# Graph sums with the rows of x held as weights and 512 coefficients streamed, turned back by transposes

### What is the reference?

```python
def _layernorm(x): return (x - mean(x)) / sqrt(var(x) + 1e-5)

# x: 4096 x 128, adj: 4096 x 4096 (0 or 1), fp32
left  = context @ W_common.T @ w_left  + b_left
right = context @ W_common.T @ w_right + b_right
logits = left[:, None] + right[None, :]
logits = where(logits >= 0, logits, 0.2 * logits)
logits = where(adj <= 0, -inf, logits)
x = x + relu(softmax(logits, axis=-1) @ _layernorm(x))
# then a mixture of 8 experts (128 -> 512 -> 128, exact gelu), the best 2 of each row, on _layernorm(x)
x = x + experts(_layernorm(x))
```

### What does the change do?

A block's sum is one product: the 128 columns of `xh` are the weights and the 512 coefficients of `pbuf` move, into one bank of PSUM, with feature down the partitions. Groups alternate between two banks. `xh` loses its 129th column: the denominator's column takes the place of feature 127. ACT copies the 128 x 512 sums to SBUF, PE turns them back with four transposes after block 1 of the next group (`graph_rows`), and VectorE, at block 6 instead of 4, takes the reciprocal of the denominators, sums the other 127 features and writes minus that sum into column 127. Relu reads PSUM instead of SBUF. The columns of the experts' norm weights are turned later in group 2, since their bank is used for the turned sums.

```diff
@@ -44,7 +44,7 @@
 E = 8
 H = 512
 HB = H // P
-DA = D + 1
+F = D - 1
 SLOPE = 0.2
 EPS = 1e-5
 CT = 4
@@ -119,8 +119,7 @@
 
         mring = sb("mask_ring", [P, RING, IT, JC], U8)
         xt = sb("x_rows", [P, T, D])
-        xh_all = sb("x_norm_aug", [P, T, DA + 1])
-        xh = xh_all[:, :, 0:DA]
+        xh = sb("x_norm_and_ones", [P, T, D])
         beta_row = sb("beta_row", [P, 2, GI])
         left_row = sb("left_row", [P, GI])
         wide = sb("wide", [P, 2 * E * H])
@@ -133,7 +132,8 @@
         b2_row = sb("b2_row", [P, E * D])
         minus_b = sb("minus_ln_b_columns", [P, E])
         pbuf = sb("p_buf", [P, DEEP, GI])
-        gsum = sb("graph_sums", [P, IT, DA])
+        gsumT = sb("graph_sums_T", [P, GI])
+        others = sb("sum_of_other_features", [P, IT])
         ident = sb("ident", [P, P])
         warm = sb("warm", [P, 1])
         ones = sb("ones", [P, P])
@@ -216,7 +216,7 @@
 
 
         QT = T // 4
-        flat_xh = xh_all[:].rearrange("p t d -> p (t d)")
+        flat_xh = xh[:].rearrange("p t d -> p (t d)")
         flat_masks = mring[:].rearrange("p a b c -> p (a b c)").bitcast(FP32)
         flat_ring = ring[:].rearrange("p a b c -> p (a b c)")
         res = [flat[:, n * 2 * QT * D:(n + 1) * 2 * QT * D].rearrange("p (k t d) -> p k t d", k=2, t=QT)
@@ -244,7 +244,7 @@
         var_ready, rstd_ready = sem("var_ready"), sem("rstd_ready")
         tested, turned, masked, p_free = (
             sem(n) for n in ("adj_tested", "adj_turned", "masked", "p_free"))
-        sums_free, first_sums = sem("sums_free"), sem("first_sums_done")
+        sums_saved, rows_ps = sem("sums_saved"), sem("graph_rows_ps")
         y_ready, yT_ps, yT_sb, lg_ps, lg_in, lg_exp = (sem(n) for n in ("y_ready", "yT_ps", "yT_sb", "lg_ps", "lg_in", "lg_exp"))
         rden_ok, relu_ok, x_new, stats_ok, norm_ok = (sem(n) for n in ("rden_ok", "relu_ok", "x_new", "stats_ok", "norm_ok"))
         xn_ready, pay_ready, either_ok, rank_ps, slot_ok, scattered = (sem(n) for n in ("xn_ready", "pay_ready", "either_ok", "rank_ps", "slot_ok", "scattered"))
@@ -284,6 +284,10 @@
         out_v = out.rearrange("(g p i) d -> p g (i d)", p=P, i=IT)
         context_v = context.rearrange("(g p i) k -> p g (i k)", p=P, i=IT)
         x_v = x.rearrange("(g p i) d -> p g (i d)", p=P, i=IT)
+
+        def graph_bank(g):
+
+            return BETA if g < G - 1 else Y_T
 
         def wait_tested(engine, n):
 
@@ -481,7 +485,7 @@
                 pool.wait_ge(x_stats, k + 1)
                 at = slice(XT * k, XT * (k + 1))
                 moments([stats[:, at, n] for n in range(6)], [ms[:, n, at] for n in range(8)], XT, x_norm_ok, 2 * k - 2,
-                        xh[:, at, D])
+                        xh[:, at, F])
 
 
             pool.wait_ge(consts, 3)
@@ -628,7 +632,7 @@
                                  ps[:, 0, 0:4 * PAIRS].rearrange("p (t o) -> p t o", o=2), ACT.Copy).then_inc(first_lr, 1)
             test(0)
             act.wait_ge(allmax, 1)
-            nc.scalar.activation(xh[:, :, D], lr[:, 1], ACT.Exp, bias=rmax[:, 3:4], scale=SLOPE).then_inc(v_ready, 1)
+            nc.scalar.activation(xh[:, :, F], lr[:, 1], ACT.Exp, bias=rmax[:, 3:4], scale=SLOPE).then_inc(v_ready, 1)
             nc.scalar.activation(wv[:], lr[:, 1], ACT.Exp, bias=rmax[:, 2:3], scale=1.0 - SLOPE).then_inc(v_ready, 1)
 
             def beta_exp(g):
@@ -645,15 +649,15 @@
 
             def save_sums(g):
 
-                for k, (s, n) in enumerate(((first_sums, g + 1), (p_free, (g + 1) * NB))):
-                    act.wait_ge(s, n)
-                    nc.scalar.activation(gsum[:, 2 * k:2 * k + 2].rearrange("p b d -> p (b d)"),
-                                         ps[:, SUMS + k, 0:2 * DA], ACT.Copy).then_inc(sums_free, 1)
+                act.wait_ge(p_free, (g + 1) * NB)
+                if g:
+                    act.wait_ge(rows_ps, g)
+                nc.scalar.activation(gsumT[:], ps[:, SUMS + g % 2], ACT.Copy).then_inc(sums_saved, 1)
 
             def post_relu(g):
                 act.wait_ge(rden_ok, g + 1)
                 for i in range(IT):
-                    last = nc.scalar.activation(y1[:, i], gsum[:, i, 0:D], ACT.Relu, scale=rden[:, i:i + 1])
+                    last = nc.scalar.activation(y1[:, i], ps[:, graph_bank(g), i * P:(i + 1) * P], ACT.Relu, scale=rden[:, i:i + 1])
                 last.then_inc(relu_ok, 1)
 
             def post_norm(g):
@@ -684,7 +688,7 @@
             def normal_x(k):
                 act.wait_ge(x_norm_ok, 2 * k)
                 for t in range(XT * k, XT * (k + 1)):
-                    nc.scalar.activation(xh[:, t, 0:D], xt[:, t], ACT.Identity, scale=ms[:, 6, t:t + 1], bias=ms[:, 7, t:t + 1]).then_inc(xh_ok, 1)
+                    nc.scalar.activation(xh[:, t, 0:F], xt[:, t, 0:F], ACT.Identity, scale=ms[:, 6, t:t + 1], bias=ms[:, 7, t:t + 1]).then_inc(xh_ok, 1)
 
             def high_w1(e):
 
@@ -733,7 +737,7 @@
                         serve(g - 1)
                     if g == G - 1 and c == 7:
                         gelu_table()
-                    if g == 2 and c == 1:
+                    if g == 2 and c == 6:
                         ln_columns()
                     if c == 6 and g < G - 1:
                         beta_exp(g + 1)
@@ -826,11 +830,11 @@
 
                 dve.wait_ge(rstd_ready, 1)
                 dve.wait_ge(v_ready, 1)
-                own(nc.vector.tensor_tensor(ms[:, 6, 0:XT], ms[:, 5, 0:XT], xh[:, 0:XT, D], ALU.mult))
+                own(nc.vector.tensor_tensor(ms[:, 6, 0:XT], ms[:, 5, 0:XT], xh[:, 0:XT, F], ALU.mult))
 
             def normal(t):
 
-                nc.vector.tensor_scalar(xh[:, t, 0:D], xt[:, t], ms[:, 3, t:t + 1], ms[:, 6, t:t + 1],
+                nc.vector.tensor_scalar(xh[:, t, 0:F], xt[:, t, 0:F], ms[:, 3, t:t + 1], ms[:, 6, t:t + 1],
                                         ALU.subtract, ALU.mult).then_inc(xh_first, 1)
 
             def dot(t, o):
@@ -875,8 +879,11 @@
 
 
             def post_sums(g):
-                dve.wait_ge(sums_free, 2 * g + 2)
-                nc.vector.reciprocal(rden[:], gsum[:, :, D]).then_inc(rden_ok, 1)
+                dve.wait_ge(rows_ps, g + 1)
+                rows = ps[:, graph_bank(g)].rearrange("p (i d) -> p i d", i=IT)
+                own.mark(nc.vector.reciprocal(rden[:], rows[:, :, F]))
+                own(nc.vector.tensor_reduce(others[:], rows[:, :, 0:F], AX_X, ALU.add))
+                nc.vector.tensor_scalar(rows[:, :, F], others[:], -1.0, None, ALU.mult).then_inc(rden_ok, 1)
 
             def post_stats_of(g, k, i):
 
@@ -942,7 +949,7 @@
                 dve.wait_ge(yT_ps, G - 1)
                 own.wait()
                 for i in range(IT):
-                    own.mark(nc.vector.tensor_scalar(y1[:, i], gsum[:, i, 0:D], rden[:, i:i + 1], 0.0, ALU.mult, ALU.max))
+                    own.mark(nc.vector.tensor_scalar(y1[:, i], ps[:, Y_T, i * P:(i + 1) * P], rden[:, i:i + 1], 0.0, ALU.mult, ALU.max))
 
             def last_x():
 
@@ -1064,7 +1071,7 @@
                            21: early_left, 26: early_left_too, 28: take_early}
 
 
-            services = {4: post_sums,
+            services = {6: post_sums,
                         12: lambda g: post_stats_of(g, 0, 0), 13: lambda g: post_stats_of(g, 0, 2),
                         19: lambda g: post_stats_of(g, 1, 0), 20: lambda g: post_stats_of(g, 1, 2),
                         22: post_logits, 23: post_top, 24: post_which, 25: post_chosen,
@@ -1307,15 +1314,22 @@
                         pe.wait_ge(xh_first, b + 1)
                     else:
                         pe.wait_ge(xh_ok, b - XT + 1)
+                if b == 0 and g >= 2:
+                    pe.wait_ge(sums_saved, g - 1)
+                nc.tensor.matmul(ps[:, SUMS + g % 2], xh[:, b], pbuf[:, b % DEEP], start=(b == 0), stop=(b == NB - 1)).then_inc(p_free, 1)
+
+            def graph_rows(g):
+
+                pe.wait_ge(sums_saved, g + 1)
+                if g == G - 1:
+                    pe.wait_ge(slot_ok, g)
+                elif g:
+                    pe.wait_ge(relu_ok, g)
+                    if g == 2:
+                        pe.wait_ge(ln_cols_ok, 1)
                 for i in range(IT):
-                    if b == 0 and i % 2 == 0 and g:
-                        pe.wait_ge(sums_free, 2 * (g - 1) + (i // 2 + 1))
-                    at = ps[:, SUMS + i // 2, (i % 2) * DA:(i % 2 + 1) * DA]
-                    last = nc.tensor.matmul(at, pbuf[:, b % DEEP, i * P:(i + 1) * P], xh[:, b],
-                                            start=(b == 0 and i % 2 == 0), stop=(b == NB - 1), skip_group_check=True)
-                    if b == NB - 1 and i == 1:
-                        last.then_inc(first_sums, 1)
-                last.then_inc(p_free, 1)
+                    last = nc.tensor.transpose(ps[:, graph_bank(g), i * P:(i + 1) * P], gsumT[:, i * P:(i + 1) * P], ident[:])
+                last.then_inc(rows_ps, 1)
 
             def post_T(g):
```

(9 more changed lines are left out.)

### Where does the old version spend its time?

How to read it: one execution, slowest core, us unless ns; L and a number is a source line. 1 busy time by engine, 2 the same in 40 slices (tenths; PEclk the granted TensorE clock), 3 DMA queues, 4 the chain that set the end, 5 groups by cost and what they waited for, 6 DMA issues and landing times.

```text
span 453.6 us, 11789 instructions
## 1 busy us (share of the span) xinstructions
PE 421.8 (93%) x3664; PEld 416.7 (92%) x3665; DVE 342.1 (75%) x1050; ACT 320.4 (71%) x618; POOL 240.0 (53%) x437
## 2 busy tenths in 40 slices
PE   5699989999999999999999999989998999999950
PEld 5589989999999999999999999989998999999950
DVE  4899979799788788778888799878777545545554
ACT  2388974973884974693884973378987998999940
POOL 5046213264264264464465464467578888766680
PEclk9999999999999999999999999999999999999995
DMA  8999999999987899979897860112254322322765
GB/s 306 388 386 348 325 357 275 368 340 391 296 287 257 280 321 307 361 207 338 279 272 263 283 218 14 47 49 68 64 144 120 99 84 84 94 76 75 238 236 197
DMA packets 62399, 103.69 MB, mean 229 GB/s; under 512 B 5894, under 2 KB 19880, under 8 KB 62344
## 3 DMA queue, kind: packets, MB, share of 16 engines
q1 hardware_dynamic: 56656, 91.49, 61.8%
q0 software_dynamic: 4848, 9.94, 6.4%
q10 hardware_dynamic: 840, 1.57, 0.9%
HBM read 89.50 MB, written 13.48 MB: 227 GB/s over the span
## 4 chain that ended last, share of the span: by engine, by line
PE 63%; DMA 11%; ACT 7%; DVE 6%; POOL 4%; issue 4%; SPq 2%; DVEq 1%; ACTq 1%; POOLq 0%
PE psum L1314 39%; PE psum L1404 9%; PE psum L1363 7%; DMA adj_ring<-in_adj 5%; PE psum L1298 5%; DMA x_rows<-in_x 3%; ACT mask_ring L608 2%; DMA routed_rows<-payload,slot 2%; POOL results L592 1%; PE psum L1349 1%; PE psum L1329 1%; ACT hidden_T L766 1%; ACT tile_T_high L754 1%; SPq L331 1%; DVE tile_T_low L1165 1%
## 5 line engine op out<-in xcount | busy, mean ns | idle before, releaser
L1314 PE MATMUL psum<-x_norm_aug,p_buf 128*128 128x129 f32 x2048 | 246.9, 277 | 4.4 <-DVE p_buf L1108 2.3
L1314 PEld LDWEIGHTS psum<-x_norm_aug,p_buf 128*128 128x128 f32 x2048 | 237.5, 193 | 6.0 <-DVE p_buf L1108 5.8
L1108 DVE SCALAR_TENSOR_TENSOR p_buf<-beta_row,right_weight,psum 128x512 f32<-128x512 f32 x256 | 186.1, 743 | 24.1 <-PE psum L1314 17.1
L608 ACT ACTIVATE mask_ring<-adj_ring 128x1024 uint8<-128x1024 f32 x128 | 126.0, 1045 | 11.3 <-DMA adj_ring<-in_adj 11.3
L592 POOL DMA_INDIRECT results<-y_out,tile_dest x78 | 78.8, 1010 | 21.0 <-issue 18.0
L1404 PE MATMUL psum<-wide,hidden_T 128*128 x624 | 76.0, 275 | 0.1
L508 POOL DMA_INDIRECT routed_rows<-payload,slot x64 | 63.2, 987 | 19.3 <-issue 19.0
L1404 PEld LDWEIGHTS psum<-wide,hidden_T 128*128 128x128 f32 x624 | 72.9, 191 | 0.3 <-issue 0.3
L1363 PE MATMUL psum<-tile_T_high,w_of_tile 128*128 128x256 f32 x312 | 64.7, 290 | 0.0
L766 ACT ACTIVATE hidden_T<-psum,ln_and_b_columns 128x256 f32<-128x256 f32 x156 | 60.6, 468 | 1.2 <-issue 0.6
L1363 PEld LDWEIGHTS psum<-tile_T_high,w_of_tile 128*128 128x128 f32 x312 | 50.4, 188 | 0.1
(11 more groups left out here) (208 smaller groups left out, 419.7 us busy)
## 6 DMA issues: line engine op xcount, KB each, us to landing
adj_ring<-in_adj SPq DMA_DIRECT2D x64, 1024.0 KB, 9.2
tile_rows<-routed_rows SPq DMA_DIRECT2D x39, 130.0 KB
wide<-in_L_gnn_context SPq DMA_DIRECT2D x8, 512.0 KB, 7.7
x_rows<-in_x SPq DMA_DIRECT2D x4, 512.0 KB, 12.4
wide<-in_L_ffn_W SPq DMA_DIRECT2D x1, 2048.0 KB, 14.9
x_norm_aug<-results SPq DMA_DIRECT2D x4, 512.0 KB, 7.0
left_row<-left_rows SPq DMA_DIRECT2D x7, 256.0 KB, 9.4
results<-y_out,tile_dest POOLq DMA_INDIRECT x78
```

Of the source, the lines that this page charges most:

```text
L608: last = nc.scalar.activation(mring[:, n % RING, at], ring[:, n % RING, at], ACT.Sign)
L1108: nc.vector.scalar_tensor_tensor(pbuf[:, b % DEEP], beta_row[:, g % 2], wv[:, b:b + 1], turned_mask(b), ALU.max, ALU.mult).then_inc(masked, 1)
L1314: last = nc.tensor.matmul(at, pbuf[:, b % DEEP, i * P:(i + 1) * P], xh[:, b], start=(b == 0 and i % 2 == 0), stop=(b == NB - 1), skip_grou ...
```

### What were the times without the change?

| | |
|---|---|
| median of 3 runs | 455.14 us (454.59 to 455.8) |
| the profiled execution | 455.6 us, span 453.6 us |
| PE matmul busy | 421.8 us, 93% of the span |
| VectorE busy | 342.1 us, 75% |
| ScalarE busy | 320.4 us, 71% |
| graph-sum matmuls on PE (L1314) | 2048 instructions, 246.9 us busy, 4.4 us idle before them |
| coefficient tiles on VectorE (L1108) | 256 instructions of 743 ns |
| chain that ended last | PE 63%, of it graph-sum matmuls 39%; DMA 11%, ACT 7%, DVE 6% |

### What was expected?

The prediction took TensorE to set the pace in the graph layer and summed 8.5 + 2 - 3.5 - 1 - 2 to a gain of 4 us, so 451.0 us, with 447.5 to 454.0 in 8 cases of 10.

### Faster or slower?

Faster: a run takes 1.2% less time than it did.

The kernel takes 449.6 us (median of 4 runs, 449.55 to 450.51) against 455.47 us of the kernel before beside it: 5.9 us less, ratio 0.988 (95% interval 0.986 to 0.990). The profiled execution has a span of 447.6 us, before 453.6 us.

The account below looks back on a forecast made before the run.

Parts of the forecast that it names:

- Time goes with columns, not with instructions: TensorE's products in the graph layer: 512 columns take about 430 ns, a block 33 ns less, 8.5 us over 256 blocks.
- Eight columns fewer a block: TensorE's products in the graph layer: a block moves 1024 columns where it moved 1032.
- Two banks, 2 us of waiting removed: Ends of groups in the graph layer: two banks take away some 2 us of waiting.
- The transposes back, 3.5 us for eight: TensorE in the graph layer: four added transposes a group cost 0.44 us, 3.5 us for eight.
- VectorE's longer service, about 1 us, ahead of an experts' tile: Fits VectorE's idle time in most groups, but delays TensorE by about 1 us ahead of the experts' first tiles.
- the DMA engines are full until about 105 us: Kernel until about 105 us: full DMA engines mean this part can hardly become faster, costing another 2 us.
- The sum: Whole kernel: 8.5 + 2 - 3.5 - 1 - 2, a gain of 4 us.
- The way to the other side: Every group: VectorE's added service and transpose wait starve TensorE by over a microsecond, ending at 459 us; slower by over 0.3%: 0.10.

### Why was the prediction right, and where a term of it was wrong?

The prediction was 451.0 us (447.5 to 454.0), faster; measured were 449.6 us.

The main cause of the gain is the smaller number of matmul instructions for the same columns. A block of 128 x 512 coefficients took eight instructions of 112 ns, 893 ns, and takes two of 430 ns, 860 ns: 33 ns in each of 256 blocks, 8.5 us. With the product cut again into four pieces of 128 columns, and all else as changed, the kernel took 457.6 us, more than before the change (455.4 us), and its blocks 893 ns again.

- **Time goes with columns, not with instructions.** The prediction read this from two early rows, four matmuls of 128 columns and two of 256 in nearly the same time, and so expected 430 ns for 512 columns and 33 ns less a block. Both came out. But the early matmuls ran at half the later pace (228 ns for 128 columns), so they show the proportion and not the few ns of an instruction; the 107 to 108 ns that the prediction took for 128 columns of a long instruction stood in no row. The trace after bears them out: 430 ns for 512 columns are 107.5 ns for 128. Had each instruction cost 112 ns whatever its columns, TensorE would have been spared 670 ns a block, 170 us in all.
- **Eight columns fewer a block.** They were named beside the six instructions fewer, but give nothing: 128 columns took 112 ns as 129 did. All of the 33 ns comes from fewer, longer instructions. From 512 to 256 columns the price is 0.836 ns a column and about 2 ns an instruction; instructions of 128 columns lie some 3 ns over that line.
- **Two banks, 2 us of waiting removed.** The wait of 1.33 us is gone. At the place of the other, 0.70 us, the group still takes 0.69 us longer than one without waits, where it took 0.95 us longer before; so about 1.6 us of the 2 came out. But the second bank is worth more than that to this form: with all groups in one bank the kernel took 455.8 us, the whole gain lost, because TensorE then waits for ScalarE's copy at every group's end, 0.58 us at five of the seven and 1.3 and 1.5 us at the other two.
- **The transposes back, 3.5 us for eight.** Issued twice, they made a group without waits 0.44 us longer, the two experts' tiles around the eighth set 0.44 us further apart, and the kernel 3.8 us slower: they cost TensorE their full time.
- **VectorE's longer service, about 1 us, ahead of an experts' tile.** The distance between the first two tiles grew by 0.92 us. 0.44 us of this are the eighth set of transposes, so that the sum counted them twice; about 0.5 us is the sum over 127 features, which vanished when only 7 were summed. In the groups the sum cost nothing: with the short sum a group without waits still took 32.97 us.
- **The term that was wrong: the DMA engines are full until about 105 us, so that this part can hardly become faster, which costs another 2 us.** The DMA engines were as full as before (shares of 1.01 and 1.03) and moved a little more, 351 and 334 GB/s against 347 and 333. A load held the kernel back once, at the start: VectorE waited 0.76 us for rows of x at 29.55 us, and of a lead of 0.86 us that the kernel had before its first product 0.40 us were left at 34 us. Over the next 74 us, with the DMA engines just as full, the lead grew by 3.2 us (0.4 us of moved work taken off); 72 shorter blocks and the lost wait of 1.33 us, less two sets of transposes, give 2.8 us. So in this execution the full engines took nothing from the gain that the sum counts. Late loads are a risk even so: with the product in two pieces TensorE waited 1.83 us at the end of the first group, behind a load of adj.
- **The sum.** Without the DMA term it is 8.5 + 2 - 3.5 - 1 = 6 us, and measured are 5.9 us. Part of this agreement is luck: the waits gave 1.6 us and not 2, and the service cost 0.5 us and not 1, which nearly cancel (8.5 + 1.6 - 3.5 - 0.5 = 6.1 us).
- **The way to the other side, a starved TensorE in every group, 459 us,** didn't come about: TensorE's waits for coefficients rose from 2.3 to 3.5 us in all, and the rise stands in the first group, ahead of any such service, and before the last blocks.

By the traces an fp32 product of 512 columns takes 860 ns, 1.68 ns a column, at a granted clock of 1.00, the level of 2.4 GHz. By the Trainium skill, page "FP8 and Floating Point Precision", section "TensorE Precision Notes", a true fp32 product makes four passes through the array; the trace agrees, four columns at 2.4 GHz being 1.67 ns.

The Trainium skill, page "TensorE: Matmul & The Clock Gate", section "Back-to-back issue gap", gives for one matmul its columns at 2.4 GHz and 2.5 ns on top, and says that short matmuls paired with weight loads take longer than this. As an estimate from that page, with two passes in an instruction, 512, 256 and 128 columns would take 429, 216 and 109 ns; the traces show 430, 216 and 112 ns, and agree in both points. The section's other figure, 131 ns for 512 columns in a sustained stream, is not borne out here in fp32: two passes would be 262 ns, measured are 430.

### What carries over to other kernels?

Where both operands of an fp32 product could be the weights, let the longer one move, up to a whole bank of PSUM: the columns cost the same, and what is saved is a few ns for each instruction left out, which pays only over thousands of instructions. Count against it what the turned result needs: transposes on the same engine at their full price, and a second bank, since one long product holds its bank until its last column (without it a group's end cost 0.6 us or more here). Don't write off a gain because another engine, here the DMA engines, is full, unless the trace shows the bottleneck waiting for it in that stretch.

### What did the runs show of the hardware that had not been expected?

In a stream of fp32 matmuls with a new weight load for each, 128 and 129 moving columns took the same 112 ns, while 256 and 512 took 216 and 430 ns, 0.836 ns a column and 2 ns for the instruction; by that line 128 would take 109 ns. With 128 columns the weight loader was hardly idle (238.0 us busy with these loads, 4.3 us idle before them); with 512 it was busy 89.7 us and idle 84.4 us. The runs don't show whether this is what the 3 ns are.
